# A transformer block with 16 small heads: the attention transposes moved behind the value product in TensorE's order

### What does this kernel compute?

```python
def _L0_cond_ref(x, c, W_ada, b_ada, Wq, bq, Wk, bk, Wv, bv, Wo, bo, W1, b1, W2, b2):
    ada = (c @ W_ada + b_ada)[:, None, :]
    shift1, scale1, gate1, shift2, scale2, gate2 = jnp.split(ada, 6, axis=-1)
    h = _layernorm(x) * (1.0 + scale1) + shift1
    Q = (h @ Wq + bq).reshape(B, N, NHEAD, HEAD_DIM)
    K = (h @ Wk + bk).reshape(B, N, NHEAD, HEAD_DIM)
    V = (h @ Wv + bv).reshape(B, N, NHEAD, HEAD_DIM)
    scores = jnp.einsum('bqhd,bkhd->bhqk', Q, K) / np.sqrt(HEAD_DIM)
    attn = jax.nn.softmax(scores, axis=-1)
    attn_out = jnp.einsum('bhqk,bkhd->bqhd', attn, V).reshape(B, N, D_MODEL)
    x = x + gate1 * (attn_out @ Wo + bo)
    h = _layernorm(x) * (1.0 + scale2) + shift2
    ff = jax.nn.gelu(h @ W1 + b1, approximate=False) @ W2 + b2
    return x + gate2 * ff
```

### What does the change do?

In the second half of a round, on TensorE's list, `attn_transposes(t - 1)` is put behind `project_v(t + 1)`; before, it stood in front. No other engine's list is changed, and no instruction, wait or buffer.

```diff
@@ def attend(t), TensorE
                 scores(n + 1)
 
                 prob_transposes(n, 0)
-                attn_transposes(t - 1)
                 if t + 1 < NS:
                     project_v(t + 1)
+                attn_transposes(t - 1)
                 prob_transposes(n, 1)
                 if t + 2 < NS:
                     project_k(t + 2)
                 if t + 1 == NS:
                     pe.wait_ge(vx_ready, NS)
                     up(0, 1)
                 out_project(t - 1)
                 values(n)
```

### What did one profiled run look like?

One profiled execution on the slowest core, in us unless ns is written; L12 is line 12 of the kernel. 1 busy time (PEld: TensorE's weight loads), 2 busy tenths in 40 slices (PEclk: granted clock), 3 DMA queues, 4 the chain that ended last, 5 costly groups with the idle time before them and its releaser, 6 DMA issues.

```text
span 173.4 us, 5378 instructions
## 1 busy us (share of the span) xinstructions
PE 153.9 (89%) x2121; PEld 115.6 (67%) x2121; DVE 145.2 (84%) x325; ACT 115.4 (67%) x188; POOL 95.9 (55%) x99
## 2 busy tenths in 40 slices
PE   1488495589999999999999999999999999999992
PEld 0453264367677777777777768588778878868870
DVE  2698975899999989989899899976797999739673
ACT  2329369677858477565684735788858877958970
POOL 7329953708528957083290571894095985983200
PEclk9999999999999999999999999999999999999999
DMA  4940064035353452443614530000002202202103
GB/s 149 272 110 0 4 174 138 4 83 91 72 96 49 97 92 53 83 70 71 105 25 82 96 67 20 2 6 4 0 0 60 64 0 60 60 0 64 44 29 109
DMA packets 13286, 11.29 MB, mean 65 GB/s; under 512 B 1727, under 2 KB 11214, under 8 KB 13262
## 3 DMA queue, kind: packets, MB, share of 16 engines
q1 hardware_dynamic: 12126, 10.17, 27.2%
q10 hardware_dynamic: 1136, 0.79, 1.8%
HBM read 3.35 MB, written 2.10 MB: 31 GB/s over the span
## 4 chain that ended last, share of the span: by engine, by line
PE 62%; DVE 12%; POOL 11%; ACT 6%; issue 4%; DMA 2%; SPq 1%; POOLq 0%; ACTq 0%
PE ps_o L422 14%; PE ps_p L408 9%; PE ps_s L398 8%; PE ps_b L440 4%; DVE hid_lo L845 4%; POOL hT L292 3%; ACT kexp L643 2%; PE ps_q L359 2%; PE ps_b L446 2%; PE ps_q L362 2%; DMA bias_rows<-in_L_cond_bv_dram 2%; PE ps_q L360 2%; POOL xn L287 2%; POOL rstd L261 2%; PE ps_b L435 2%
## 5 line engine op out<-in xcount | busy, mean ns | idle before, releaser
L292 POOL TENSOR_TENSOR hT<-hT,adaT 128x512 f32<-128x512 f32 x15 | 17.7, 1182 | 40.2 <-DVE hT L789 40.2
L674 ACT ACTIVATE probT<-ps_p 128x512 f32<-128x512 f32 x32 | 19.2, 600 | 26.2 <-PE ps_p L408 26.2
L845 DVE TENSOR_TENSOR hid_lo<-hid,hid_hi 128x512 fp32r<-128x512 f32 x32 | 26.0, 820 | 7.7 <-ACT hid L700 7.7
L422 PEld LDWEIGHTS ps_o<-vexp,probT 128*32 128x32 f32 x1024 | 23.3, 110 | 11.5 <-issue 8.1
L296 POOL TENSOR_TENSOR h_lo<-hT,h_hi 128x512 fp32r<-128x512 f32 x14 | 18.0, 1287 | 17.4 <-ACT h_hi L688 17.4
L422 PE MATMUL ps_o<-vexp,probT 128*32 128x36 f32 x1024 | 25.2, 199 | 2.7 <-ACT probT L674 2.7
L805 DVE TENSOR_REDUCE smax<-ps_s 128x32 f32<-128x1024 f32 x16 | 19.6, 1223 | 2.6 <-PE ps_s L398 2.4
L408 PE MATMUL ps_p<-ident,prob 128*128 128x128 f32 x128 | 20.2, 281 | 0.8 <-ACT probT L674 0.7
L261 POOL TENSOR_TENSOR rstd<-var,minus_half 128x4 f32<-128x4 f32 (+1 forms) x17 | 17.1, 1007 | 5.8 <-DVE var L781 5.1
L408 PEld LDWEIGHTS ps_p<-ident,prob 128*128 128x128 f32 x128 | 14.1, 140 | 9.2 <-issue 7.5
L809 DVE TENSOR_TENSOR sdif<-ps_s,smax 128x1024 f32<-128x1024 f32 x16 | 19.6, 1225 | 0.5
(11 more groups left out here) (157 smaller groups left out, 344.6 us busy)
## 6 DMA issues: line engine op xcount, KB each, us to landing
kexp<-kTm SPq DMA_DIRECT2D x48, 64.0 KB, 2.3
vexp<-vx SPq DMA_DIRECT2D x32, 72.0 KB, 2.0
x_sb<-in_x_dram SPq DMA_DIRECT2D x7, 256.0 KB, 4.7
out_dram<-x_sb SPq DMA_DIRECT2D x7, 256.0 KB, 2.3
w_sb<-in_L_cond_W_dram SPq DMA_DIRECT2D x2, 256.0 KB, 4.5
x_sb<-in_x_dram SPq DMA_DIRECT2D x2, 128.0 KB, 2.8
wada_sb<-in_L_cond_W_ada_dram ACTq DMA_DIRECT2D x1, 256.0 KB, 4.7
wada_sb<-in_L_cond_W_ada_dram ACTq DMA_DIRECT2D x1, 128.0 KB, 3.0
```

What stands on the lines that cost most here:

```text
L292: pool.tensor_tensor(h, h, ada(SHIFT2 if u >= NS else SHIFT1, u % NS), ALU.add).then_inc(h_ready, 1)
L422: last = nc.tensor.matmul(ps_o[b * N:(b + 1) * N, o:o + Q4 * VW], probT[n % 2][:, j, g * P + b * N:g * P + (b + 1) * N], vexp[p][:, :, ((n ...
L674: nc.scalar.activation(probT[n % 2][:, j, :], ps_p[:, :], ACT.Copy).then_inc(probT_ready, 1)
L845: nc.vector.tensor_tensor(hid_lo[:, c, :], hid[:, c, :], hid_hi[:, c, :], ALU.subtract).then_inc(hid_lo_ready, 1)
```

### What were the times without the change?

| | |
|---|---|
| median of 3 runs (range) | 175.95 us (175.88 to 176.79) |
| the profiled execution | 175.21 us, its span 173.4 us |
| TensorE matmul busy | 153.9 us (89%) |
| VectorE busy | 145.2 us (84%) |
| ScalarE busy | 115.4 us (67%) |
| GpSimd busy | 95.9 us (55%) |
| TensorE busy, 80 to 95 us | 15.00 of 15.00 us |
| VectorE, ScalarE busy, 80 to 95 us | 13.99 and 8.31 us |
| granted TensorE clock, all stretches | 1.00 |

### What was predicted before the run?

TensorE was taken as the limit, busy in all 15.00 us from 80 to 95 us. About 0.45 us once, less later absorption, plus a little from tight rounds: 175.95 + 0.4 = 176.3 us, range 175.7 to 177.2.

### What happened to the run time?

The edit cost 0.6% of the run time.

The changed kernel took 176.56 us (median; 175.49 to 178.22), the kernel before beside it 175.93 us (174.36 to 177.16): ratio 1.006, 95% interval 1.0034 to 1.0085. In a later comparison the same kernel gave 0.9986 (0.9953 to 1.0018), while an unchanged copy of the kernel before, beside it, gave 0.9962 (0.9923 to 1.0001). The ratios, and the means by clock further down, leave out three slow runs: 178.22 us of the changed kernel here, and 177.57 and 177.88 us in the later comparison. A ratio is not that of the two medians, which here lie 0.63 us or 0.36% apart. With comparisons of the same kernel that differ this much, the size has to be read from the traces.

The account below looks back on a forecast made before the run.

Parts of the forecast that it names:

- the value product as 0.70 us: Second half of a round on TensorE: attention transposes, and with them ScalarE's copy attnT, end 0.70 us later.
- TensorE would stand still for 0.4 to 0.5 us: Round six, no key product: the copy ends at 100.48 us, the projection's weights were loaded at 99.96, so TensorE waits.
- Rounds one to five: Rounds with a key product: copy ends at 88.96 us, weights loaded at 89.01; cost 0 to 0.1 us each, likeliest nearly nothing.
- The other way that the prediction priced: Longer handover from copy to projection: five tight rounds lose 0.1 to 0.2 us each, 177.2 us; slower by over 0.5% had 0.17.
- The second probability copy: On ScalarE behind attnT: moves from 88.74 to about 88.96 us, ends near 89.56, ahead of the value matmuls at 90.19.
- The value product, which comes 0.44 us sooner: On TensorE: VectorE reads the value product only behind its own subtraction, so coming 0.44 us sooner gains nobody anything.
- absorption: After round six: part of the about 0.45 us is absorbed later, when TensorE waits for ScalarE anyway; total put at 0.4 us.
- the band above 0.5% slower: Whole kernel's time: slower by over 0.5%, chance 0.17.
- the likeliest one: Whole kernel's time: within 0.5% of the kernel before, chance 0.79.

### Why was the prediction right, and where a step missed?

**The main cause.** The change costs 0.5 us, 0.3% of the time, and the whole of it is one new wait of TensorE: in round six, the one round with a value product and no key product, the output projection waits for ScalarE's copy of the attention tile. With the move made in round six alone the wait stood there in full, and the part of the span behind round one's first values, ahead of which the change touches nothing, was 136.15 us; with round six alone put back it was 135.57, where the kernel before had 135.68 and an unchanged copy of it 135.51, and the changed one 136.05 and 136.09.

**How the wait comes about.** The prediction took the value product as 0.70 us by which the attention transposes and their copy come later. Counted from the end of the first probability transposes in round six (98.66 us before, 98.92 after), the attention transposes ended 0.71 us later, and the copy began 0.64 us later (at 0.53 us before, at 1.17 after). The 0.06 us between that and the forecast is time that the copy had spent behind another one in the old order: ScalarE was still at the first probability tile when the transposes ended at 99.10 us, and took the attention tile at 99.19.

```profile
98.70 0.60 ACT L674 ACTIVATE probT<-ps_p 128x512 f32<-128x512 f32 x1 [0.33 <-PE ps_p L408]
```

In the new order the copy waits for the transposes alone. From the end of those transposes the copy and its two handovers take 0.02 + 0.61 + 0.04 = 0.67 us, and then the projection takes 1.12 us instead of 0.86, since its weights are no longer loaded ahead of it: both start at 100.74 us, where before the load stood at 99.96, 0.27 us ahead of the projection's place in the chain at 100.23. Only 0.44 us of probability transposes stand in between. 0.67 + 1.12 - 0.44 - 0.86 gives 0.49 us, and the time from round five's values to round six's grew by 0.52 us (11.35 against 10.83). The prediction said that TensorE would stand still for 0.4 to 0.5 us; the two times it named for this, 100.48 and 99.96, lie 0.52 apart. It left out the 0.06 us and the handover of 0.04 us, which nearly cancel, so a part of the close agreement is luck. The Trainium skill, in "Perfetto Trace Analysis", section "Per-engine timelines", says that another engine sees a semaphore only once its update has propagated behind the instruction's end; the 0.04 us between the copy's end and the projection agree with it.

**Rounds one to five cost nothing.** The prediction said that a key product of three matmuls, between the second probability transposes and the projection, just covers the copy: it was to end 0.05 us before the weight load, and did so 0.11 us before (89.16 against 89.27), the 0.06 us again. The other way that the prediction priced, a handover so long that each of these five rounds loses 0.1 to 0.2 us, did not come: with the move in rounds one to five alone, the values begin 11.53 to 11.55 us apart, and in the kernel before 11.52 or 11.53. With the key product moved behind the projection in the changed kernel there were six such waits, 2.9 us together, and the kernel took 1.5% longer than the one before (1.1 to 2.0%); the same edit in the order of before made no wait and no difference that can be measured (ratio 1.0015, 0.9977 to 1.0052). That is the test of the mechanism: the effect follows the missing cover, and only in the new order.

**The second probability copy and the value product.** The second probability copy stands behind the attention tile's on ScalarE. It was forecast to begin as the attention tile's copy ends, and so 0.2 us later than before. It began at 89.05 us, 0.11 us before the copy ahead of it ended, and was done 0.8 us before the value matmuls. The step was a little too careful and changed nothing. The value product, which comes 0.44 us sooner, was forecast to help nobody, and did not: in round six VectorE began to read it 1.92 us behind the first probability transposes, before (100.58 us) as after (100.84).

**The step that missed: absorption.** The prediction let a part of the wait be absorbed later, when TensorE waits for ScalarE anyway, and came to 0.4 us. That later wait is in round seven, for the copy of a probability tile. It stands in the chains of waits of the kernel before and of the changed kernel (start us, us, what):

```profile
109.50 0.03 issue
109.53 0.60 ACT probT L674
110.14 0.14 issue
```

```profile
110.28 0.02 issue
110.30 0.60 ACT probT L674
110.91 0.14 issue
```

It is as long as it was and 0.77 us later, 0.26 of which the changed kernel's trace was behind already in round five. ScalarE begins that copy 0.02 to 0.03 us behind TensorE's own transposes, so it is late by whatever TensorE is late, and absorbs nothing. From round six's values to the end of VectorE's last operation it takes 69.99 us in the kernel before, and 69.97 and 69.96 in the two traces of the changed one: at most 0.03 us of the 0.52 was gone at the end.

**The size that the first comparison showed.** It gave 1.006 (1.0034 to 1.0085), about 1 us, double of what the traces show, though its medians lay only 0.63 us apart. That is in the band above 0.5% slower, to which the prediction gave 0.17, and not in the likeliest one; the later comparison gave 0.9986 for the same kernel, and 0.9962 for an unchanged copy of the kernel before. No second cost was found: rounds two to five and the part behind round six are as long as before. What differs is the start. In the eight traces taken, round one's first values begin from 37.72 to 39.13 us, ahead of the first work that the change touches, at 37.72 us in both traces with a granted clock of 1.00 up to there and later in all six with a dip. The clock fell to 0.50 from 30 to 32 us in the changed kernel's first trace and from 34 to 36 us in the copy's. TensorE had been busy for 0.13 of 2.00 us from 26 to 28 us in the one, and for 0.55 of 2.00 us from 32 to 34 in the other. But in the kernel before it was busy for 0.00 and 0.40 of 2.00 us in these two stretches, and its clock stayed at 1.00, so a stretch with little work does not settle by itself whether an execution has a dip, and what does is open. The Trainium skill, in "TensorE: Matmul & The Clock Gate", section "What's actually happening", says that the array's clock has two levels, 1.2 and 2.4 GHz, set by how busy it has been. The copy's granted clock of 0.50, the lower of the two, with matmuls of 0.43 against 0.23 us agrees with the levels.

The mean granted clock on record for each run shows what this does to a comparison. It is missing for the kernel before in the first comparison alone. In all the others, the kernels without an exposed wait (the kernel before, its copy, its form with the key product moved, and round six put back) and those with one (the changed kernel and the move in round six alone) took:

| granted clock of the run | no wait: mean (runs) | one wait: mean (runs) |
|---|---|---|
| 0.997 to 1.000 | 174.79 us (15) | 175.49 us (9) |
| 0.985 to 0.990 | 175.78 us (20) | 176.00 us (11) |
| 0.977 to 0.981 | 176.40 us (50) | 176.86 us (24) |

At every clock the wait costs, by 0.7, 0.2 and 0.5 us. But runs of the lowest group take 1.4 to 1.6 us more than those of the highest, three times the effect. In the later comparison five of the changed kernel's twelve runs were in the highest group, and two of 23 of the kernel before: by an estimate from these counts, (5 / 12 - 2 / 23) times 1.6 us, that gave the changed kernel 0.5 us back and hid the wait. In the first comparison two of the changed kernel's 22 runs were in it. The clocks of the kernel before were not recorded there, but eight of its 22 times were 175.01 us or less, and of the 15 times that short in the table's column without a wait, 14 are in the highest group. By the same estimate (8 - 2) / 22 times 1.6 us is 0.4 us, which with the wait's 0.5 makes 0.9 of the 1 us measured. So the excess of the first comparison is most likely an uneven share of dips; without the missing clocks it isn't shown.

### What carries over to other kernels?

On an engine that is always busy and works in program order, as TensorE here, a swap cost nothing by itself; look for the consumer whose operand makes a round trip through another engine, and add up what stands between producer and consumer against that trip (here 0.67 us) in every variant of the loop body. Rounds in which a part of the work drops out, as round six here, lose their cover first. A later wait on an engine that is itself fed by the delayed one absorbs next to nothing (here 0.03 of 0.52 us). Effects of 0.3% are read from a late common point in the traces, or between runs of the same granted clock, sooner than from whole times.

### What was not expected of the hardware?

The same program's traces differ by 1 us before anything under study has run: 37.72 and 38.69 us to round one's first values, with the granted clock at 1.00 throughout in one and at 0.50 from 34 to 36 us in the other, and the little work ahead of the dip was there in both. And ScalarE's copies overlap a little in the record: one began at 89.05 us, 0.11 us before the recorded end of the one ahead of it.
